# The head of an attention kernel: ScalarE masks and V copy ahead of its transfers, casts on GpSimd, reordered direct scores

**Trace summary.** How to read it: one execution, slowest core, us unless ns; L and a number is a source line. 1 busy time by engine, 2 the same in 40 slices (tenths; PEclk the granted TensorE clock), 3 DMA queues, 4 the chain that set the end, 5 groups by cost and what they waited for, 6 DMA issues and landing times.

```text
span 292.8 us, 7519 instructions
## 1 busy us (share of the span) xinstructions
PE 276.2 (94%) x3000; PEld 105.2 (36%) x3000; DVE 137.4 (47%) x406; ACT 271.0 (93%) x314; POOL 66.7 (23%) x142
## 2 busy tenths in 40 slices
PE   7978988999999999999999999999999999999996
PEld 2844332222222222123234124545543345434454
DVE  5876957686151558526262026532131453246114
ACT  8778899899999999999999999999999998999952
POOL 3646465423404012040040120110102010103003
PEclk9999999999999999999999999999999999999999
DMA  6343443004610000000000730001000000100000
GB/s 202 113 116 97 127 122 100 0 3 109 169 48 2 4 0 2 0 0 2 2 0 3 204 86 2 2 2 36 2 3 2 2 1 2 38 2 2 21 0 18
DMA packets 15833, 12.08 MB, mean 41 GB/s; under 512 B 2146, under 2 KB 14803, under 8 KB 15795
## 3 DMA queue, kind: packets, MB, share of 16 engines
q1 hardware_dynamic: 15170, 10.97, 13.6%
q0 software_dynamic: 192, 0.39, 0.5%
q10 hardware_dynamic: 432, 0.20, 0.3%
HBM read 4.21 MB, written 1.05 MB: 18 GB/s over the span
## 4 chain that ended last, share of the span: by engine, by line
PE 51%; ACT 24%; issue 13%; DVE 9%; DMA 1%; POOL 0%; ACTq 0%; DVEq 0%
PE po L1280 25%; ACT pbuf L801 23%; PE ps L1254 15%; PE pm L1296 1%; PE pm L1344 1%; PE pm L1290 1%; PE pm L1302 1%; PE pm L1350 1%; PE pm L1358 1%; DMA xs<-x_dram 1%; PE ps L1296 1%; DVE rest L898 1%; DVE xn L498 1%; DVE rot L905 1%; PE pm L1354 1%
## 5 line engine op out<-in xcount | busy, mean ns | idle before, releaser
L801 ACT ACTIVATE pbuf<-ps 128x1024 f32<-128x1024 f32 (+1 forms) x280 | 253.7, 1066 | 7.2 <-PE ps L1254 6.2
L1280 PE MATMUL po<-pbuf,va 128*9 128x256 f32 (+3 forms) x1792 | 143.8, 426 | 1.3 <-DVE oq L878 1.0
L1254 PE MATMUL ps<-qst,kst 64*128 64x256 bf16 (+3 forms) x888 | 96.5, 298 | 7.2 <-ACT pbuf L801 3.7
L713 POOL TENSOR_SCALAR_AFFINE_SELECT pbuf<-pbuf 128x256 f32<-128x256 f32 (+1 forms) x104 | 47.8, 481 | 193.2 <-ACT pbuf L801 192.7
L1254 PEld LDWEIGHTS ps<-qst,kst 64*128 64x128 bf16 x888 | 30.4, 94 | 104.3 <-ACT pbuf L801 77.2
L1280 PEld LDWEIGHTS po<-pbuf,va 128*9 128x9 f32 x1792 | 35.2, 89 | 55.4 <-issue 33.2
L878 DVE STREAM_TRANSPOSE oq<-po 128x256 f32<-128x256 f32 (+1 forms) x24 | 12.9, 538 | 60.0 <-PE po L1280 59.6
L898 DVE TENSOR_TENSOR rest<-pm,sinT 32x512 f32<-32x512 f32 x16 | 11.0, 687 | 0.3
L1046 DVE TENSOR_TENSOR xs<-pm,xs 128x512 f32<-128x512 f32 (+1 forms) x4 | 2.5, 625 | 12.7 <-PE pm L1358 12.7
L1016 DVE TENSOR_TENSOR xs<-pm,xs 128x512 f32<-128x512 f32 (+1 forms) x4 | 2.5, 625 | 12.0 <-PE pm L1344 12.0
L1296 PE MATMUL ps<-xnT,wqkv 128*128 128x256 f32 (+1 forms) x24 | 7.9, 458 | 0.0
(11 more groups left out here) (184 smaller groups left out, 199.7 us busy)
## 6 DMA issues: line engine op xcount, KB each, us to landing
qst<-parts SPq DMA_DIRECT2D x18, 128.0 KB, 2.5
kst<-parts SPq DMA_DIRECT2D x18, 128.0 KB, 2.5
xs<-x_dram SPq DMA_DIRECT2D x4, 256.0 KB, 3.7
cosT<-rope_c_dram SPq DMA_DIRECT2D x3, 256.0 KB, 4.0
sinT<-rope_s_dram SPq DMA_DIRECT2D x3, 256.0 KB, 4.3
out_dram<-xs SPq DMA_DIRECT2D x3, 256.0 KB, 2.5
kst<-parts SPq DMA_DIRECT2D x8, 64.0 KB, 2.2
qst<-parts SPq DMA_DIRECT2D x7, 64.0 KB, 2.4
```

What stands on the lines that cost most here:

```text
L713: ins = nc.gpsimd.affine_select(out=edge, in_=edge, compare_op=ALU.is_ge, fill=0.0, base=0, pattern=[[0, edge.shape[1]], [1, P]], channel_ ...
L801: nc.scalar.activation(probs[:, :, 0:width], ps[:, SLOT[u], :, 0:width], ACT.Exp, scale=SCALE).then_inc(exp_ready, 1)
L1254: ins = nc.tensor.matmul(ps[:, SLOT[u], e, place:place + n], side(kst, e)[:, g * 2 + pair, key:key + P], side(qst, e)[:, g * 2 + pair, q:q ...
L1280: ins = nc.tensor.matmul(po[32 * j:32 * j + DH + 1, output(i, g, q0, n)], va[:, kt, g * GH + j, :], pbuf[:, u % NPB, at:at + n], start=blk ...
```

**Timings so far.**

| | before |
|---|---|
| median of 3 runs | 294.49 us (294.4 to 294.54) |
| the profiled execution | 294.56 us |
| its span in the profile | 292.8 us |
| TensorE busy | 276.2 us (94%) |
| ScalarE busy | 271.0 us (93%) |
| VectorE busy | 137.4 us (47%) |
| GpSimd busy | 66.7 us (23%) |
| exponentials, L801 | 253.7 us in 280 instructions |

**Task.**

```python
def attn(x, w_qkv, w_out):                       # x [1, 2048, 128], 16 heads of width 8
    q, k, v = split(x @ w_qkv, 3)                # each to [heads, tokens, 8]
    q, k = apply_rope(q, cos, sin), apply_rope(k, cos, sin)
    scores = einsum('bhqd,bhkd->bhqk', q, k) * 8 ** -0.5
    attn = softmax(where(causal, scores, finfo.min))
    return einsum('bhqk,bhkd->bhqd', attn, v) merged over heads @ w_out

def ffn(x):                                      # E = 6 routed experts of rank 16, top 2, one shared
    base_out = x @ base_W.T + base_b
    shared_out = (x @ shared_A.T) @ shared_B.T
    gate = softmax(x @ router_W.T + router_b)    # the two largest kept, renormalised
    routed_out = sum_e sparse_w[e] * (x @ routed_A[e].T) @ routed_B[e].T
    return base_out + shared_out + routed_out

x = x + attn(layernorm(x))
x = x + ffn(layernorm(x))
```

**Change tried.** ScalarE copies V of the second 256 tokens and masks heads 2 and 3 before it issues its query transfers, and issues two of them; the third one, ("Q", 4), goes to the end of GpSimd's list. GpSimd makes both casts of the second queries (prep 1), which ScalarE made before its first exponential. TensorE takes the direct scores of unit 0 for heads 2 and 3 before the sum for the bound, and those of unit 1 between that sum and the turned rows. ScalarE copies the turned rows after the exponential of unit 0.

```diff
--- before.py
+++ after.py
@@ -65,8 +65,8 @@
 Q_ORDER = sorted((part, slot) for slot, (_, part) in enumerate(SLOTS))
 
 FIRST_BY_SP = (("K", 0), ("K", 1), ("K", 2), ("K", 3), ("K", 4), ("Q", 5))
-FIRST_BY_ACT = (("Q", 0), ("Q", 3), ("Q", 4))
-FIRST_BY_POOL = (("Q", 1), ("Q", 2), ("K", 5))
+FIRST_BY_ACT = (("Q", 0), ("Q", 3))
+FIRST_BY_POOL = (("Q", 1), ("Q", 2), ("K", 5), ("Q", 4))
 SECOND_BY_POOL = (0, 1, 2)
 ROOT = 0.375 ** 0.2
 ROOT_P = float(P) ** 0.5
@@ -678,7 +678,10 @@
                 normal_row(nc.gpsimd, xn[:, 1, t, :], 1, t, TC + t).then_inc(second_rows, 1)
             first_stack(pool, nc.gpsimd.dma_start, FIRST_BY_POOL, keys_by_pool[0], queries_by_pool)
             cols = local(1)
+            pool.wait_ge(roped, 3)
+            nc.gpsimd.tensor_copy(parts[:, 1, 0, cols], rot[:, 1, cols]).then_inc(query_parts, 1)
             pool.wait_ge(left_over, 3)
+            nc.gpsimd.tensor_copy(parts[:, 1, 1, cols], rest[:, 1, cols]).then_inc(query_parts, 1)
             pool.wait_ge(query_parts, 5)
             nc.gpsimd.tensor_tensor(parts[:, 1, 2, cols], rest[:, 1, cols], parts[:, 1, 1, cols],
                                     ALU.subtract).then_inc(query_parts, 1)
@@ -783,14 +786,9 @@
             nc.scalar.copy(parts[:, 0, 1, local(0)], rest[:, 0, local(0)]).then_inc(key_parts, 1)
             act.wait_ge(left_over, 2)
             nc.scalar.copy(parts[:, 1, 1, local(0)], rest[:, 1, local(0)]).then_inc(query_parts, 1)
-            first_stack(act, nc.scalar.dma_start, FIRST_BY_ACT, None, queries_by_act)
             take_v(1)
             mask_heads(HEADS_AHEAD, GH)
-            copy_product(*HEAD_PRODUCTS[0])
-            act.wait_ge(roped, 3)
-            nc.scalar.copy(parts[:, 1, 0, local(1)], rot[:, 1, local(1)]).then_inc(query_parts, 1)
-            act.wait_ge(left_over, 3)
-            nc.scalar.copy(parts[:, 1, 1, local(1)], rest[:, 1, local(1)]).then_inc(query_parts, 1)
+            first_stack(act, nc.scalar.dma_start, FIRST_BY_ACT, None, queries_by_act)
             for u, unit in enumerate(UNITS):
                 act.wait_ge(scores_ready, u + 1)
                 if u >= NPB:
@@ -800,6 +798,8 @@
                 probs = pbuf[:, u % NPB, :].rearrange("p (b q) -> p b q", b=2)
                 nc.scalar.activation(probs[:, :, 0:width], ps[:, SLOT[u], :, 0:width],
                                      ACT.Exp, scale=SCALE).then_inc(exp_ready, 1)
+                if u == 0:
+                    copy_product(*HEAD_PRODUCTS[0])
                 if u in COPIES_AT:
                     copy_product(*COPIES_AT[u])
                 for n in JOBS_AT.get(u, ()):
@@ -1489,14 +1489,15 @@
             for j in range(HEADS_AHEAD):
                 for u in range(DIRECT_UNITS):
                     first_score(u, j)
+            for j in range(HEADS_AHEAD, GH):
+                first_score(0, j)
             pe.wait_ge(const_in, 16 * 4)
             pe.wait_ge(v_ready, 1)
             pe.wait_ge(bound_ready, 1)
             sum_bound(pm[:, :]).then_inc(bound_full, 1)
+            for j in range(HEADS_AHEAD, GH):
+                first_score(1, j)
             job(*HEAD_PRODUCTS[0])
-            for u in range(DIRECT_UNITS):
-                for j in range(HEADS_AHEAD, GH):
-                    first_score(u, j)
             pe.wait_ge(ones_set, 4)
             pe.wait_ge(zeroed, 1)
             due = blocks_by_unit()
```

**After the run.** About level: a run takes 0.35% more time than it did.

The changed kernel takes 295.59 us (median of 17 runs, 294.93 to 296.69), the kernel before 294.49 us (median of 17 runs). The medians lie 1.1 us apart. The ratio worked out from the runs is 1.0035, with a 95% interval of 1.0025 to 1.0046: 0.35% slower.

The account below looks back on a forecast made before the run. The prediction took VectorE's chain to the end of `bnd` as the bound: nothing gained beyond 21 us, +0.33 for the cast, perhaps +0.1 for the flag, less slack, about +0.35 us: 294.85 us, between 294.3 and 295.6.

Parts of the forecast that it names:

- a wait that didn't grow: VectorE before L1124, waiting for the first query cast, now on GpSimd: forecast to cost +0.33 us.
- VectorE's unbroken chain to the end of `bnd`: Before unit 4's exponential at 22.22 us: VectorE's rope and bound work runs gapless to 20.57 us, releasing the bound product.
- The first exponential 1.3 us earlier: On ScalarE, which loses both second casts: its first exponential comes near 17.1 instead of 18.45 us.
- this head start: ScalarE's 1.3 us gain ends at the bound product, since VectorE's chain isn't shortened; nothing gained beyond 21 us.
- The cast on GpSimd near 0.73 us: Priced by GpSimd's subtraction against 0.40 us on ScalarE: cast ends near 17.9, L1124 starts near 18.0 instead of 17.68 us.
- Perhaps 0.1 us more at VectorE's flag: Direct scores of unit 0 on TensorE ahead of the bound sum may add 0.1 us at VectorE's flag.
- The later query transfers or masks: Holding unit 2 or the first values, they would be the source of a loss beyond 0.6 us.

**Why the prediction was right in its direction and wrong in its reason.**

The measured time of 295.59 us lies at the upper end of the range (294.3 to 295.6), and the kernel did get slower by over 0.2%, which was given a chance of 0.37; within 0.2%, at 0.52, was thought likelier. That the time lies in the range is luck. The range knew nothing of a second group of runs, 7 of 17 lay above it, at 296.12 to 296.69 us, and with two more like them the median would have been 296.1 us. The forecast of 294.85 us was a loss of 0.36 us, a third of the 1.1 us measured, and it was built on a wait that didn't grow.

**The main cause.** ScalarE's copy of the turned rows (the transposed rows of the second 512 tokens) went behind its first exponential. The product Q needs that copy, and TensorE's program has Q ahead of the scores of unit 2. The rows were turned at 16.54 us and ScalarE was idle until 17.73 us, but the copy started at 18.65 us, Q at 19.38 instead of 18.32 us, and unit 2's scores at 20.41 instead of 19.61 us. With the copy alone put back in the changed kernel the time was 294.55 us, against 294.56 us for the kernel before beside it (ratio 0.9998, 0.9989 to 1.0007); with the copy alone made late in the kernel before, it was 296.39 us (three runs at 295.7 to 295.8 us at full clock, three at 297.0 to 297.4 us). The loss has two parts:

- About 0.5 us in every run: the chain from the late copy through Q, unit 2's scores and the exponentials reaches the exponential of unit 6 at 24.12 instead of 23.73 us in the profiles. It stayed (295.06 us) when TensorE's idle time was filled with matmuls whose results nobody reads but the copy was left late.
- About 1.3 us more in 7 of 17 runs, 296.33 against 295.05 us by the medians of the groups. TensorE's mean granted clock was 0.992 to 0.994 in these runs and 0.998 to 1.0 in the others. TensorE idled 1.47 us before Q; with that time filled by five such matmuls, the lower clock came in 0 of 11 runs. A trace of the fall was caught in the kernel with the late copy alone: after 1.60 us idle, the granted clock was 0.50 from about 20.5 to 23.9 us, and Q, the two sets of scores around the bound product and the first values took 1.86 + 0.61 + 0.40 + 1.21 = 4.08 us, where the same four took 1.10 + 0.39 + 0.28 + 0.84 = 2.61 us at full clock in the changed kernel. That is 1.5 us, of the size of the gaps between the groups: 1.3 us in the changed kernel, 1.7 us in this one. The changed kernel's own slower runs weren't caught in a trace.

By the Trainium skill (TensorE: Matmul & The Clock Gate, section "What's actually happening"), the array's clock is released by activity and throttled without it, between the two levels of 1.2 and 2.4 GHz, and the activity is judged on a beat that doesn't start with the kernel. The trace agrees on the levels, 0.50 and 1.00, and a beat not tied to the kernel would fit that the same program fell in 7 of 17 runs only; no run here shows the beat itself.

**Step by step.**

- *What bounds the kernel where the change acts: VectorE's unbroken chain to the end of `bnd`, on which the bound product waits.* Right for the kernel before, and right once the copy was put back: there TensorE waited 1.22 us for it. In the changed kernel another chain was longer, and the bound product waited behind Q.
- *The first exponential 1.3 us earlier, near 17.1 us.* It started at 17.73 us, 0.72 us earlier. The difference of 0.6 us is a pause: between the turned rows and the matmul that signals unit 0 TensorE stood for about 0.77 us with nothing that the profile shows to wait for. (The profile shows 1.00 us, but the record of that matmul is missing from it.) Before, direct scores stood between the turned rows and that matmul, and the pause was 0.18 us. In the program the flag of the bound is read and branched on there, which may be the reason; no run isolated it. By the rows of the traces the pause may have a share in the steady loss. With the pause of before, the late copy and Q would have come some 0.6 us earlier, an estimate from these rows, and the lag in the profiles is 0.4 us. So the late copy might then have cost nothing in the runs at full clock. No run took the pause away, so this isn't shown.
- *That this head start is worth nothing past the bound product.* Right, and shown: with the copy put back, the changed kernel equals the one before.
- *The cast on GpSimd near 0.73 us, so that VectorE starts its next subtraction, L1124, 0.33 us later.* This step failed. The cast took 0.40 us, L1124 started at 17.68 us in both kernels, and with the casts alone moved the kernel took 294.43 us (ratio 0.9996, 0.9987 to 1.0004). The price was borrowed from a subtraction, which reads two tensors; the cast reads one. By the Trainium skill (GPSIMD Engine Reference, section 3.1, Elementwise — side-by-side cycle accounting), GpSimd's `tensor_tensor` is slow because its two inputs take turns at one read port, at about 2.6 cycles per element, while a body of one or two operations runs at 1.03; at 1.2 GHz and 256 elements that makes an estimate of 0.55 against 0.22 us, 0.33 us apart. The trace agrees on the difference: 0.73 us (before) and 0.78 us (changed) for the subtraction and 0.40 us for the cast, 0.33 to 0.38 us apart, though each took some 0.2 us longer than its estimate.
- *Perhaps 0.1 us more at VectorE's flag, from the direct scores ahead of the bound sum.* It didn't come: VectorE's work behind the flag started at 15.77 us, against 15.79 us before.
- *The later query transfers or masks might hold unit 2 or the first values.* They didn't. GpSimd's masks were forecast 0.5 us later, near 20.0 us; they started at 19.39 us, against 19.54 us before, and the first three were done at 20.75 us, ahead of the values at 21.08 us. With the copy put back but the transfers issued as in the changed kernel, unit 2's scores started at 19.32 us, 0.14 us behind the end of the exponential of unit 0, and the time was that of the kernel before.
- *What was missed.* The copy's move stands in the diff, but the prediction gave it no term. It was to be followed from the copy to its reader Q, and from there to the scores behind Q in TensorE's program. This is the step that failed by leaving a term at nothing: the runs showed 0.5 us for it at full clock. The second part, the clock, had no term either: it cost 1.3 us in 7 of 17 runs.

**What to carry to other kernels.**

When a copy between engines is moved, price it by its reader: the reader stands in a program too, and everything behind it moves along. An engine that idles with a ready input behind a later instruction in its own order, as ScalarE did for 1.2 us, is the sign of it. And a new idle gap on TensorE can cost more than its length: look at the granted clock of every run, not only of the profiled one, before a spread of times is called noise.

**What the runs showed of the hardware beyond that.**

In the kernel before with the copy alone made late, one idle time of 1.60 us, on a TensorE at full clock, was followed by the lower clock in 3 of 6 runs. The changed kernel, with 1.47 us idle and a pause of 0.77 us shortly ahead of it, had the lower mean clock in 7 of 17 runs. In the one fall that a trace shows, the low level came not in the gap but behind it, from about 20.5 us, with TensorE at work again since 20.29 us. A cast from float32 to bfloat16 of 128 x 256 elements took 0.40 us on GpSimd, as on ScalarE.
